# State rows turned by a transposing DMA, unread products on ones, and a new sequence in a graph network stack on eight cores

### Which function is being tuned?

```python
# x (128, 128, 128), adj (128, 128, 128); HEADS = 8, five layers in L1
x = layernorm(x + attention(x, adj))       # scores + log(adj + 1e-6), softmax, heads, @ Wo.T + bo
x = layernorm(x + gated_unit(x, adj))      # below
x = layernorm(x + dad(adj) @ (x @ W.T + b))
x = layernorm(x + relu(((1 + eps) * x + adj @ x) @ W1 + b1) @ W2 + b2)

def gated_unit(x, adj):
    A = (adj != 0).astype(x.dtype)
    h = x
    for l in range(5):
        m = jnp.einsum('bnd,de->bne', h, weight[l])
        agg = jnp.einsum('bij,bid->bjd', A, m)
        gi = agg @ w_ih.T + b_ih           # i_r, i_z, i_n
        gh = h @ w_hh.T + b_hh             # h_r, h_z, h_n
        r = sigmoid(i_r + h_r)
        z = sigmoid(i_z + h_z)
        n = tanh(i_n + r * h_n)
        h = (1.0 - z) * n + z * h
    return h
```

### What was edited?

The turning of the state in rounds 1 to 4 goes to one DMA per group and round, which reads `h16` and writes `hn16` turned, both in SBUF; the steps on TensorE and ScalarE and their banks are gone. TensorE gets `warm_up` steps: 12 products on a tile of ones at its very start, and 10, 2, 2, 1 and 1 in the dense layers of the last group. Nothing reads them. The order of the loads is new: query and key weights of the first set first, the attention weights and all behind them in that queue only once the turned input of group 0 has landed, `load_group:0` ahead of the adjacency and the weights of the gated unit. The sequences of all engines and the bank orders are laid out anew.

```diff
+WARM_UPS = (12, 10, 2, 2, 1, 1,)
 SCHEDULE = {
     "sync": """
-        load_turned:0 load_attention_weights:0 load_turned:1 load_qk_weights:0.1 load_qk_weights:0 load_adj:0
-        load_adj:1 load_gru_weights:0 load_group:1 load_group:0 load_tail_weights:0 load_group:2 load_adj:2
-        load_group:3 load_adj:3 load_turned:2 load_turned:3 store:0 store:1 store:2 store:3 store:3.1
+        load_qk_weights:0 load_turned:0 load_qk_weights:0.1 load_attention_weights:0 load_turned:1 load_group:0
+        load_gru_weights:0 load_adj:0 load_group:2 load_group:1 load_turned:2 load_adj:1 load_tail_weights:0
+        load_group:3 load_turned:3 load_adj:2 load_adj:3 turn_state:0.1 turn_state:1.1 turn_state:0.2 turn_state:2.1
+        turn_state:1.2 turn_state:3.1 turn_state:0.3 turn_state:2.2 turn_state:1.3 turn_state:3.2 turn_state:0.4
+        turn_state:2.3 turn_state:1.4 turn_state:3.3 turn_state:2.4 turn_state:3.4 store:0 store:1 store:2 store:3
+        store:3.1
     """,
     "tensor": """
-        project_values:0 project_values:1 project:0.0 project:0.1 project:0.2 query_rows:0.0 input_product:0
+        warm_up:0 project:0.0 project:0.1 project:0.2 project:0.3 query_rows:0.0 query_rows:0.1 project_values:0
...
-        last_sums:3 first_dense:3 first_dense:3.1 last_dense:3 last_sums:3.1 first_dense:3.2 first_dense:3.3
-        last_dense:3.1
+        warm_up:0.1 last_sums:3 warm_up:0.2 first_dense:3 first_dense:3.1 warm_up:0.3 last_dense:3 last_sums:3.1
+        warm_up:0.4 first_dense:3.2 first_dense:3.3 warm_up:0.5 last_dense:3.1
...
             def load_attention_weights(t, _):
+
+                sp.wait_ge(xT_loaded[0].sem, xT_loaded[0].after(0))
                 sp.dma_start(w_att[:], t_in["att"]).then_inc(att_loaded, 16)
...
+            def turn_state(t, s):
+
+                sp.wait_ge(hhi_sb[t].sem, hhi_sb[t].after(s + 1))
+                sp.wait_ge(hlo_sb[t], s + 1)
+                sp.dma_start_transpose(hn16[t % LANES][:].rearrange("p a g n -> p (a g) n"),
+                                       h16[t % LANES][:].rearrange("p a w -> p (a w)")).then_inc(rows_turned_sb[t], 16)
...
-            def rows_turned(t, s):
-                l, cols, gs = step(t, s)
-                act.wait_ge(hn_ps[t].sem, hn_ps[t].after(s + 1 - CHAINS))
-                act.activation(hn16[t % LANES][:, :, gs], place("hn", t, s)[:].bitcast(F16)[:, 0:2 * CW].rearrange(
-                    "p (a g n) -> p a g n", a=2, g=CG), ACT.Copy).then_inc(hn_sb[t].sem, 1)
...
+            def make_warm_tile(t, _):
+                dve.memset(warm_tile[:], 1.0).then_inc(warm_made, 1)
...
+            def warm_up(t, k):
+                dst = take("warm", 0, k)
+                pe.wait_ge(warm_made, 1)
+                for _ in range(WARM_UPS[k]):
+                    ins = pe.matmul(dst[:], warm_tile[:, 0:P], warm_tile[:], start=True, stop=True)
+                ins.then_inc(warmed, 1)
...
-            def turn_state(t, s):
-                l, cols, gs = step(t, s)
-                dst = take("hn", t, s)[:].bitcast(F16)
-                pe.wait_ge(ident16_made, 1)
-                pe.wait_ge(hlo_sb[t], s + 1)
-                for a in range(2):
-                    for g in range(CG):
-                        n = a * CG + g
-                        at = (s % CHAINS) * CG + g
-                        ins = pe.transpose(dst[:, n * P:(n + 1) * P], h16[t % LANES][:, a, at * P:(at + 1) * P], ident16[:])
-                ins.then_inc(hn_ps[t].sem, 1)
...
             def neighbours(t, s):
...
                 if l:
-                    pe.wait_ge(hn_sb[t].sem, hn_sb[t].after(s + 1 - CHAINS))
+                    pe.wait_ge(rows_turned_sb[t], 16 * l)
                 else:
                     pe.wait_ge(nlo_sb.sem, nlo_sb.after(t, 2))
```

More of the change, by code:

```diff
@@ L64 @@
[L64 to L68, removed]
+        make_one_rows:0 make_consts:0 make_blank:0 make_blank:0.1 first_residual:0 weigh_in_place:0.0
@@ new lines @@
+        weigh_in_place:0.1 without_diagonal:0 weigh_in_place:0.2 weigh_in_place:0.3 first_residual:1 first_residual:2
+        inverse_root_degree:0 without_diagonal:1 weigh_in_place:1.0 inverse_root_degree:1 first_residual:3
+        with_own_state:0 with_own_state:1 weigh_in_place:1.1 weigh_in_place:1.2 scale_rows:0 scale_rows:1
+        weigh_in_place:1.3 inverse_deviation:0 weigh_in_place:2.0 weigh_in_place:2.1 inverse_deviation:0.4
+        weigh_in_place:2.2 without_diagonal:2 weigh_in_place:2.3 state_low:0.0 inverse_deviation:1
@@ new lines @@
+        inverse_deviation:1.4 without_diagonal:3 inverse_root_degree:2 weigh_in_place:3.0 weigh_in_place:3.1
+        state_low:1.0 with_own_state:2 with_own_state:3 state_low:0.1 weigh_in_place:3.2 weigh_in_place:3.3
+        scale_rows:2 inverse_root_degree:3 inverse_deviation:2 scale_rows:3 state_low:1.1 inverse_deviation:2.4
+        inverse_deviation:3 state_low:2.0 inverse_deviation:3.4 state_low:0.2 state_low:3.0 state_low:2.1
+        state_low:1.2 state_low:3.1 state_low:0.3 state_low:2.2 state_low:1.3 state_low:3.2 state_low:0.4
@@ new lines @@
+        state_low:2.3 state_low:1.4 state_low:3.3 state_low:2.4 inverse_deviation:0.1 inverse_deviation:1.1
+        state_low:3.4 inverse_deviation:0.2 last_residual:0 inverse_deviation:2.1 inverse_deviation:1.2
+        inverse_deviation:0.3 centre:0 last_residual:1 last_norm:0 inverse_deviation:2.2 inverse_deviation:3.1
+        inverse_deviation:3.5 last_residual:2 centre:1 inverse_deviation:1.3 last_norm:1 inverse_deviation:3.2
+        inverse_deviation:2.3 centre:2 last_residual:3 last_norm:2 inverse_deviation:3.6 last_residual:3.1
@@ L69 @@
+        inverse_deviation:3.3 inverse_deviation:3.7
     """,
     "scalar": """
[L71 to L74, removed]
@@ new lines @@
+        heads_out:0.0 raise_adj:2 input_weights:0.2 input_weights:0.3 input_weights:0.4 exps:1.0 exps:1.1 exps:1.2
+        exps:1.3 heads_out:0.1 queries:2.0 keys:2.0 exps:1.4 exps:1.5 exps:1.6 exps:1.7 queries:2.1 keys:2.1 values:2
+        heads_out:1.0 attended:0 attended:0.1 raise_adj:3 heads_out:1.1 exps:2.0 exps:2.1 exps:2.2 exps:2.3
+        queries:3.0 values:3 keys:3.0 exps:2.4 exps:2.5 exps:2.6 exps:2.7 high_weights:0 attended:1 keys:3.1 norm0:0
+        attended:1.1 first_rows_high:0 norm0:0.1 first_state:0 heads_out:2.0 first_state:0.1 first_rows_high:0.1
@@ new lines @@
+        state_high:0 queries:3.1 heads_out:2.1 norm0:1 sums_high:0 hidden_half:0 first_state:1 first_rows_high:1
+        norm0:1.1 reset_gate:0 update_gate:0 first_rows_high:1.1 exps:3.0 exps:3.1 exps:3.2 exps:3.3 attended:2
+        attended:2.1 first_state:1.1 state_high:1 candidate:0 sums_high:1 heads_out:3.0 state_high:0.1 exps:3.4
+        exps:3.5 exps:3.6 exps:3.7 hidden_half:1 reset_gate:1 update_gate:1 candidate:1 heads_out:3.1 sums_high:0.1
+        hidden_half:0.1 state_high:1.1 reset_gate:0.1 norm0:2 attended:3 update_gate:0.1 candidate:0.1 first_state:2
@@ new lines @@
+        norm0:2.1 attended:3.1 first_rows_high:2 first_state:2.1 first_rows_high:2.1 state_high:2 norm0:3 sums_high:2
+        first_rows_high:3 first_state:3 sums_high:1.1 hidden_half:2 state_high:0.2 norm0:3.1 reset_gate:2
+        first_rows_high:3.1 update_gate:2 hidden_half:1.1 first_state:3.1 candidate:2 reset_gate:1.1 state_high:3
+        sums_high:3 state_high:2.1 sums_high:0.2 hidden_half:0.2 update_gate:1.1 candidate:1.1 hidden_half:3
+        reset_gate:3 update_gate:3 state_high:1.2 sums_high:2.1 candidate:3 reset_gate:0.2 update_gate:0.2
@@ new lines @@
+        hidden_half:2.1 reset_gate:2.1 update_gate:2.1 state_high:3.1 candidate:0.2 candidate:2.1 sums_high:1.2
+        hidden_half:1.2 state_high:0.3 reset_gate:1.2 update_gate:1.2 state_high:2.2 sums_high:3.1 candidate:1.2
+        hidden_half:3.1 state_high:1.3 reset_gate:3.1 sums_high:0.3 hidden_half:0.3 update_gate:3.1 candidate:3.1
+        reset_gate:0.3 sums_high:2.2 hidden_half:2.2 update_gate:0.3 sums_high:1.3 hidden_half:1.3 reset_gate:2.2
+        state_high:3.2 candidate:0.3 update_gate:2.2 candidate:2.2 state_high:0.4 reset_gate:1.3 update_gate:1.3
@@ new lines @@
+        state_high:2.3 sums_high:3.2 candidate:1.3 hidden_half:3.2 reset_gate:3.2 update_gate:3.2 state_high:1.4
+        candidate:3.2 sums_high:2.3 hidden_half:2.3 sums_high:0.4 state_high:3.3 hidden_half:0.4 reset_gate:2.3
+        update_gate:2.3 reset_gate:0.4 sums_high:1.4 candidate:2.3 update_gate:0.4 hidden_half:1.4 sums_high:3.3
+        candidate:0.4 reset_gate:1.4 state_high:2.4 update_gate:1.4 candidate:1.4 hidden_half:3.3 reset_gate:3.3
+        update_gate:3.3 norm1:0 norm1:0.1 candidate:3.3 sums_high:2.4 second_turned:0 hidden_half:2.4 state_high:3.4
@@ L117 @@
-        maxes:3.0 maxes:3.1 maxes:3.2 maxes:3.3 shifted:0.0 maxes:3.4 shifted:0.4 maxes:3.5 maxes:3.6 maxes:3.7
-        first_rows_low:0 first_rows_low:0.1 sums_inverse:2.0 lower_queries:3.0 lower_queries:3.1 normalise:2.0
```

(124 more changed lines are left out.)

141 lines of the change are left out of this document (17 added, 124 removed).

### Where does the old version spend its time?

How to read it: one execution, slowest core, us unless ns; L and a number is a source line. 1 busy time by engine, 2 the same in 40 slices (tenths; PEclk the granted TensorE clock), 3 DMA queues, 4 the chain that set the end, 5 groups by cost and what they waited for, 6 DMA issues and landing times.

```text
span 232.8 us, 5188 instructions; the slowest of 8 cores (229.1 to 232.8 us)
## 1 busy us (share of the span) xinstructions
PE 200.4 (86%) x1833; PEld 128.1 (55%) x1833; DVE 183.4 (79%) x472; ACT 163.0 (70%) x290; POOL 99.7 (43%) x107
## 2 busy tenths in 40 slices
PE   0996999999799889999999999998999796793770
PEld 0643566758675645455645555554654655573550
DVE  4276879798998977996978695999699988967233
ACT  2334665778578989999999899989888586540220
POOL 5254897944727653123133111112313353474421
PEclk9999999999999999999999999999999999999555
DMA  5999410000000000000000000000000010001100
GB/s 114 215 194 302 141 46 4 3 1 3 3 0 4 3 0 0 3 1 0 3 1 3 0 0 0 3 0 0 3 1 3 0 39 8 0 4 45 45 23 23
DMA packets 3912, 7.22 MB, mean 31 GB/s; under 512 B 432, under 2 KB 1072, under 8 KB 3888
## 3 DMA queue, kind: packets, MB, share of 16 engines
q1 hardware_dynamic: 3888, 6.90, 11.1%
HBM read 5.85 MB, written 1.05 MB: 30 GB/s over the span
## 4 chain that ended last, share of the span: by engine, by line
PE 43%; DVE 23%; ACT 12%; issue 10%; DMA 5%; SPq 3%; POOL 3%; POOLq 0%; DVEq 0%; ACTq 0%
PE bank L1281 19%; DMA adjT<-in_adj_T 5%; PE bank L1169 4%; PE bank L1380 4%; PE bank L1217 4%; PE bank L1388 4%; DVE maxima L943 3%; DVE stats L994 2%; PE bank L1324 2%; PE bank L1338 2%; POOL e L650 2%; PE bank L1164 2%; PE bank L1201 2%; ACT hn L819 2%; DVE bank L1071 2%
## 5 line engine op out<-in xcount | busy, mean ns | idle before, releaser
L655 POOL TENSOR_TENSOR h<-hT,h 128x512 f16<-128x512 f32 x20 | 23.2, 1159 | 58.3 <-ACT h L782 53.2
L1281 PE MATMUL bank<-h,w_hh 128*128 128x512 f16 x180 | 45.1, 379 | 0.0
L1281 PE MATMUL bank<-agg,w_in 128*128 128x512 f16 x180 | 43.6, 379 | 0.5 <-DVE agg L1042 0.5
L598 POOL TENSOR_TENSOR rstd<-var_eps,power 128x2 f32<-128x2 f32 (+1 forms) x23 | 19.0, 826 | 33.3 <-DVE var_eps L999 33.2
L1281 PEld LDWEIGHTS bank<-agg,w_in 128*128 128x128 f16 x180 | 16.9, 97 | 19.9 <-issue 2.1
L1281 PEld LDWEIGHTS bank<-h,w_hh 128*128 128x128 f16 x180 | 16.1, 98 | 15.2 <-DVE hn L1049 0.6
L650 POOL TENSOR_TENSOR e<-e,adj_eps 128x512 f32<-128x512 f32 x16 | 20.1, 1274 | 6.6 <-ACT e L730 6.6
L943 DVE TENSOR_REDUCE maxima<-bank 128x4 f32<-128x512 f32 x32 | 20.2, 682 | 1.4 <-issue 1.4
L1049 DVE SCALAR_TENSOR_TENSOR hn<-t_r,bank 128x512 f32<-128x512 f32 x20 | 13.7, 684 | 8.1 <-ACT t_r L806 8.0
L747 ACT ACTIVATE x<-x,shift,rstd 128x128 f32<-128x128 f32 x40 | 16.6, 486 | 4.2 <-DVE shift L1006 4.1
L787 ACT ACTIVATE hn<-bank 128x1024 f16<-128x1024 f16 x16 | 16.4, 1023 | 2.8 <-PE bank L1324 2.6
(11 more groups left out here) (120 smaller groups left out, 426.1 us busy)
## 6 DMA issues: line engine op xcount, KB each, us to landing
xT<-in_x_T SPq DMA_DIRECT2D x4, 256.0 KB, 4.8
adj<-in_adj SPq DMA_DIRECT2D x4, 256.0 KB, 9.2
x<-in_x SPq DMA_DIRECT2D x4, 256.0 KB, 11.4
adjT<-in_adj_T SPq DMA_DIRECT2D x4, 256.0 KB, 11.6
out<-x SPq DMA_DIRECT2D x3, 256.0 KB, 2.5
w_tail<-in_tail SPq DMA_DIRECT2D x1, 457.5 KB, 12.0
w_gru<-in_gru SPq DMA_DIRECT2D x1, 387.0 KB, 9.2
w_l<-in_L_weight_T SPq DMA_DIRECT2D x1, 320.0 KB, 8.3
```

The costliest lines, as they stand in the source:

```text
L598: pool.tensor_tensor(rstd[n][t][:, gs], var_eps[n][t][:, gs], power[:, gs], ALU.pow).then_inc(done, 1)
L655: pool.tensor_tensor(h16[t % LANES][:, 1, cols], hT[t][:, cols], h16[t % LANES][:, 0, cols], ALU.subtract).then_inc(hlo_sb[t], 1)
L1281: ins = pe.matmul(dst[:, 0:CW], w(a)[:, cols], state(b), start=(start and n == 0), stop=(stop and n == 2))
```

### How fast was the old version?

| what | value |
|---|---|
| time, median of 3 runs (range) | 234.62 us (234.27 to 234.78) |
| the profiled execution, its time and its span | 234.64 us, 232.8 us |
| spans of the cores | 229.1 to 232.8 us |
| TensorE (PE) busy | 200.4 us, 86% |
| VectorE (DVE) busy | 183.4 us, 79% |
| ScalarE (ACT) busy | 163.0 us, 70% |
| GpSimd (POOL) busy | 99.7 us, 43% |
| chain that ended last, by engine | PE 43%, DVE 23%, ACT 12%, issue 10%, DMA 5% |

### What happened to the run time?

The edit saved 4.7% of the run time.

| | before | after |
|---|---|---|
| time, median | 234.5 us (234.27 to 234.78, 4 runs) | 223.59 us (222.89 to 224.14, 4 runs) |
| ratio, 95% interval | | 0.9525 (0.9499 to 0.9552) |
| profiled execution, time and span | 234.64, 232.8 us | 224.14, 222.3 us |
| spans of the cores | 229.1 to 232.8 us | 219.3 to 222.3 us |
| PE, DVE, ACT busy | 200.4, 183.4, 163.0 us | 198.0, 184.1, 148.8 us |

A forecast was written before the change was run, and what follows sets the result against it. The prediction took TensorE to set the pace in the middle, VectorE to be the next limit there, and the end to run at half clock. Sum: 234.6 - 4.5 - 4.3 - 2.0 = 223.8, said as 224 us, range 218 to 232.

The forecast's parts named there:

- the 4.5 us of the rounds: Middle stage: turns and evictions leave TensorE and ScalarE; 4.5 us counted of about 8, as VectorE becomes the next limit.
- TensorE being 29.96 of 30 us busy: Middle stage, 115 to 145 us: TensorE sets the pace, with ScalarE busy 28.70 and VectorE 23.12 us.
- about 8 us: Middle stage: amount of which 4.5 us is counted, after 9.6 us off TensorE and 16.4 us off ScalarE.
- The price of the DMA: Rounds: each 256 KB transposing DMA takes 3 to 5 us, against 1.8 us of turn and eviction, mostly hidden.
- The end, 4.3 us: Half clock from 215 to 233 us: unread products keep it up, about 5 us less some 0.7 us they cost.
- The start, 2.0 us: TensorE's 5.31 us wait for attention weights goes and group 0 comes earlier; 2 us, as later work is partly full.
- The way to the other side: Rounds wait for transposing DMAs of 8 us or more on one queue, about 2 us each; near 239 us; slower 0.10.

### Why the prediction hit the time and missed the reasons

The forecast was 224 us and 223.59 us were measured. The sum was 4.5 us from the rounds, 4.3 us from the end and 2.0 us from the start. By VectorE's idle time the stretches gave 1.9 us (30 to 200 us), 4.9 us (from 200 us) and 4.4 us (the first 30 us). The mean of the eight cores was 2.2, 4.8 and 2.9 us. So 2.3 to 2.6 us too much for the rounds stood against too little for the start and the end; that the sum came out at 224 us is in that part luck.

**The main cause.** No part by itself carries the 10.9 us. They come from a new order of work laid out together with two changed arrivals, the loads and the turned rows, and from unread products that hold TensorE's clock. With the transposing DMA alone the kernel took 1.0032 times the time before (0.9994 to 1.0071). With the DMA taken out of the changed kernel and the turning put back on TensorE and ScalarE it took 236.0 us, and with only the old order of loads put back 235.2 us, where the kernel before took 235.0 us beside both: each undoes the whole gain, 12.0 and 11.6 us of the difference in ratio. Both are upper bounds of what the part is worth, since the rest of the order was made for the part that was taken out. Built up from the kernel before, the DMA and the unread products at the end together gave a ratio of 0.9918, or 1.9 us; the other 9.2 us came with the new order, the new loads and the unread products at the start. How these 9.2 us divide between order and loads stays open, as neither was run alone in the old kernel. The unread products are the separable part: without those at the end the ratio was 0.9624 instead of 0.9525 (2.3 us), without those at the start 0.965 (2.9 us).

**The step that failed: the 4.5 us of the rounds, put down to the work taken off TensorE and ScalarE.** It rested on TensorE being 29.96 of 30 us busy, and on "about 8 us" for which the prediction shows no sum; it gave no term to the order of the steps. With the DMA alone in the old order, TensorE's busy time between 85 and 200 us fell from 109.2 to 103.0 us, but VectorE got through less work there and not more (97.2 us, before 98.4 us), and the last update of the state started at 200.4 us and not at 197.6 us (198.2 and 196.5 us in the mean of the cores): the rounds were no shorter. Each engine runs its steps in a fixed order, and the turned rows now come 3.1 us after the issue, where the old order asks for them sooner (TensorE waited 4.3 us in three places, once 1.88 us with eight products at 1.81 us instead of 1.05 us a little behind it). In the order laid out anew TensorE waited 1.2 us, once, and VectorE's idle time in the middle fell by 1.9 us. Between 85 and 170 us it fell by 4.2 us in the mean of the cores, near the 4.5 us; 1.8 us were lost again up to 200 us. With the turning put back into that order VectorE was idle 9.3 us more in the middle, but 7.4 us of these lie above the kernel before, which paid for the same turning, so they belong to the unfitted places of the steps put back.

**The price of the DMA was right.** 3 to 5 us were estimated, 3.1 us measured, hidden in the new order but for 1.2 us of waiting on TensorE. The Trainium skill, "DMA: Bandwidth & Descriptors", section "Latency and other measured facts", gives 261 GB/s for a transposing DMA with a non-contiguous middle dimension; by that rate 256 KB would take an estimated 1.0 us. The trace has 3.1 us from issue to landing. Between 80 and 174 us, where the sixteen transfers lie, the DMA engines were busy for a share of 0.26 of 94 us, an estimated 1.5 us for each transfer, so about half of what a user of the transfer waits for here isn't the moving of packets.

**The end, 4.3 us, was right, and so was its owner.** It was put down to the unread products that hold the clock. The stretch behind the last full-rate product ahead of the gap went from 21.8 to 17.0 us, 4.8 us; in the mean of the cores from 20.8 to 16.9 us, as in three of them the clock came back before the end of the kernel before. In the old order with the DMA, the unread products alone took it from 21.1 to 17.2 us in the mean. In the new order without them it was 19.7 us. So the unread products shorten the end by 3.9 us in the old order and by 2.7 us in the new one, whose gap is 2.80 us instead of 3.67 us. In the time they were worth 2.7 and 2.3 us, with 1.5 and 1.3 us to either side.

**The start, 2.0 us, was mis-sized.** It measured 4.4 us of VectorE idle time in the slowest core and 2.9 us in the mean of the eight. Two things were left out. The first was the half clock: eight products that took 2.07 us at the start of the kernel before take 1.16 us in the changed one, and its first eight products of 512 columns take 3.67 us behind the unread products and 5.26 us without them (1.6 us more, 2.1 us in the mean of the cores). Without them the time was 2.9 us longer; what beyond these 2 us is theirs stays open. The Trainium skill, "TensorE: Matmul & The Clock Gate", section "Part 1: The HAM clock gate", says that the low level is the default and that activity lifts it; the trace agrees with its 5.26 against 3.67 us. The second was that the loads share one queue in order. With the old order of loads and the new order of work, the queue stood from 11 to 31 us behind a load that waited for VectorE, and 10.1 of the 10.5 us of extra VectorE idle time arose in the first 55 us.

**The way to the other side** that was named, a transfer of 8 us or more, did not happen (3.1 us). Its 239 us doesn't follow from its own terms either: four rounds by 2 us, less the 6.3 us of start and end, make 236.3 us. The one that lay closer was not named: a part of this change without the order that fits it is as slow as the kernel before or slower.

### What carries over to other kernels?

In a kernel whose engines follow written-out orders, an engine that is 99% busy in a stretch isn't proof that work taken off it shortens the stretch: here sixteen turns taken off TensorE and sixteen copies taken off ScalarE left the time at 1.0032 of what it was, until the orders were laid out anew. Price such parts together with the order, and check both ways, each part alone in the old order and each part taken out of the new one; here the first gave nothing and the second cost all of the gain. The second is an upper bound, as the order around the part isn't made for its absence. Look at all cores, too: the slowest one made the start's gain 4.4 us where the mean was 2.9 us. Unread products in gaps are cheap, can be added by themselves, and are worth trying at a start that waits for loads and in a thin tail.

### What did the runs show of the hardware that was not expected?

A transposing DMA of 128 by 1,024 f16 values inside SBUF lands 3.1 us after its issue (3.0 to 5.3 us over sixteen). It occupied the issuing queue for 1.23 us each, against 0.33 to 0.45 us for most plain loads when the queue was free.

TensorE's clock also fell without a long gap. In five of the eight cores of the changed kernel's profiled execution the granted clock was lower around 165 us, in none of the kernel before. Three lines of TensorE's timeline of the changed kernel there:

```profile
164.13 0.63 PE L1172 MATMUL bank<-ident,x 128*128 128x128 f32 x4 [0.45 <-issue]
165.71 1.93 PE L1177 MATMUL bank<-w_tail,w_in 128*128 128x128 f32 x8 [0.95 <-ACT w_in L691]
168.54 2.05 PE L1177 MATMUL bank<-w_l,adjT 128*128 128x128 f32 x8 [0.90 <-DVE w_l L1103]
```

Eight products take 1.93 and 2.05 us where they take 1.05 us at full clock, with no gap over 0.95 us in the 15 us ahead of them. It isn't tied to the new order: with the DMA alone in the old order the clock was lower there in two of the eight cores. It was not tried whether unread products there would gain anything; the cores without this dip had spans of 219.5 to 220.5 us, those with it 219.3 to 222.3 us.
